# A router product of the next block moved between the two groups' down products

## The edit

In the PE program, while t + 2 < NB (t = 0 and 1), the router product of block t + 2 stands after the first three chunks of the first group's down products. The last chunk of the first group follows, and then all four chunks of the second group. For t = 2, where there is no router product, the order by chunks stays. VectorE takes up the logits (`block_logits`) before the two `mask_down`, where it did so after them.

```diff
@@ vector
                 if more:
+                    if t + 2 < NB:
+                        block_logits(t + 2)
                     for g in range(t * GPB, (t + 1) * GPB):
                         mask_down(g)
                     if t + 2 < NB:
-                        block_logits(t + 2)
                         top_two(logit_b)
                         pick(logit_b)
@@ tensor
             for t in range(NB - 1):
-                for k in range(K - 1):
-                    down_part(t * GPB, k)
-                    down_part(t * GPB + 1, k)
-                down_part(t * GPB, K - 1)
-                down_part(t * GPB + 1, K - 1)
                 if t + 2 < NB:
+                    for k in range(K - 1):
+                        down_part(t * GPB, k)
                     logits_product(t + 2)
+                    down_part(t * GPB, K - 1)
+                    for k in range(K):
+                        down_part(t * GPB + 1, k)
+                else:
+                    for k in range(K):
+                        down_part(t * GPB, k)
+                        down_part(t * GPB + 1, k)
                 base(t + 1, 0)
```

## The computation

```python
# layer 0: dense product + two experts of eight, chosen per token
base   = einsum('btd,od->bto', x, W)
logits = einsum('btd,ed->bte', x, Wr) + 5.0 * one_hot(language_ids)[:, None]
topw, topi = top_k(logits, 2)
gates  = sum(one_hot(topi, 8) * softmax(topw)[..., None], axis=-2)
h      = einsum('btd,erd->bter', x, A)
x      = x + base + 2.0 * einsum('bter,bte,eor->bto', h, gates, B)
# layer 1: a low-rank adapter, one of 64 for each sequence
Bx     = einsum('bni,bri->bnr', x, B1[adapter_ids])      # "down"
x      = x + einsum('bnr,bor->bno', Bx, A1[adapter_ids]) # "up"
```

## The kernel as it stood

| | before |
|---|---|
| median of 3 runs | 96.0 us (95.85 to 96.54) |
| the profiled execution: time, span | 96.64 us, 94.9 us |
| TensorE (PE) busy | 90.4 us, 95% of the span |
| VectorE (DVE) busy | 64.0 us, 67% |
| ScalarE (ACT) busy | 44.5 us, 47% |
| GpSimd (POOL) busy | 36.5 us, 38% |
| chain that ended last, by engine | PE 92%, DVE 3% |
| granted TensorE clock | 9 of 9 tenths in all 40 slices |

### Its profile

How to read it: one execution, slowest core, us unless ns; L and a number is a source line. 1 busy time by engine, 2 the same in 40 slices (tenths; PEclk the granted TensorE clock), 3 DMA queues, 4 the chain that set the end, 5 groups by cost and what they waited for, 6 DMA issues and landing times.

```text
span 94.9 us, 2230 instructions
## 1 busy us (share of the span) xinstructions
PE 90.4 (95%) x757; PEld 74.6 (79%) x757; DVE 64.0 (67%) x219; ACT 44.5 (47%) x89; POOL 36.5 (38%) x44
## 2 busy tenths in 40 slices
PE   4999999999999999999999999999999999999960
PEld 1499888788788888888878888887888897898850
DVE  4349899299778348998407879993440569892980
ACT  2671477262799892199193394970293200000200
POOL 5000866503998700699570009992008100000000
PEclk9999999999999999999999999999999999999999
DMA  1998999953132773843347491322125703241066
GB/s 22 355 336 202 325 368 372 359 140 70 35 105 71 183 240 77 284 166 106 79 111 193 113 382 27 109 55 63 43 66 192 268 0 130 91 160 68 0 224 218
DMA packets 15684, 15.21 MB, mean 160 GB/s; under 512 B 10424, under 2 KB 11704, under 8 KB 15288
## 3 DMA queue, kind: packets, MB, share of 16 engines
q1 hardware_dynamic: 14600, 11.63, 39.0%
q0 software_dynamic: 640, 2.10, 6.8%
q10 hardware_dynamic: 432, 1.33, 4.1%
HBM read 10.81 MB, written 4.24 MB: 159 GB/s over the span
## 4 chain that ended last, share of the span: by engine, by line
PE 92%; DVE 3%; DVEq 0%; issue 0%
PE main L751 16%; PE main L757 15%; PE main L763 15%; PE side L860 6%; PE main L778 4%; PE main L777 4%; PE main L779 4%; PE side L797 3%; PE side L888 3%; PE aw_ps L829 3%; PE aw_ps L827 3%; PE aw_ps L831 3%; PE aw_ps L812 3%; PE main L911 3%; DVE xs L623 3%; PE aw_ps L797 3%
## 5 line engine op out<-in xcount | busy, mean ns | idle before, releaser
L751 PE MATMUL main<-x_hi,w_hi 128*128 128x512 f32 (+1 forms) x64 | 17.4, 393 | 0.0
L757 PE MATMUL main<-x_hi,w_lo 128*128 128x512 f32 (+1 forms) x64 | 16.8, 385 | 0.0
L763 PE MATMUL main<-x_lo,w_hi 128*128 128x512 f32 (+1 forms) x64 | 16.8, 384 | 0.0
L352 POOL TENSOR_TENSOR x_lo<-xs,x_hi 128x512 fp32r<-128x512 f32 x12 | 15.3, 1295 | 0.9 <-ACT x_hi L392 0.9
L328 POOL TENSOR_TENSOR a_rest<-rows,a_hi 128x512 f32<-128x512 f32 x6 | 7.7, 1299 | 18.0 <-DVE gate_t L559 10.4
L757 PEld LDWEIGHTS main<-x_hi,w_lo 128*128 128x128 f32 x64 | 11.8, 188 | 2.6
L763 PEld LDWEIGHTS main<-x_lo,w_hi 128*128 128x128 f32 x64 | 11.8, 188 | 2.4
L751 PEld LDWEIGHTS main<-x_hi,w_hi 128*128 128x128 f32 x64 | 11.5, 188 | 2.7 <-issue 0.4
L580 DVE TENSOR_TENSOR xs<-main,xs 128x512 f32<-128x512 f32 x15 | 10.0, 684 | 2.9 <-PE main L779 2.8
L425 ACT ACTIVATE a_ops<-a_hi 64x512 fp32r<-64x512 f32 x12 | 7.6, 631 | 7.6 <-POOL a_rest L328 7.5
L451 ACT ACTIVATE down_ops<-down 64x128 fp32r<-64x128 f32 x24 | 7.4, 309 | 7.0 <-DVE down L595 6.6
(11 more groups left out here) (129 smaller groups left out, 144.9 us busy)
## 6 DMA issues: line engine op xcount, KB each, us to landing
out_t<-xs SPq DMA_DIRECT2D x16, 256.0 KB, 2.3
xs<-x_t SPq DMA_DIRECT2D x2, 1024.0 KB, 4.8
b1s<-b_t SPq DMA_DIRECT2D x64, 32.0 KB, 1.8
xs<-x_t SPq DMA_DIRECT2D x4, 256.0 KB, 4.2
ws<-w_t SPq DMA_DIRECT2D x4, 256.0 KB, 4.7
xs<-x_t ACTq DMA_DIRECT2D x1, 1024.0 KB, 8.2
gate_rows<-gate_rows_t SPq DMA_DIRECT2D x3, 256.0 KB
b0s<-b_t SPq DMA_DIRECT2D x1, 256.0 KB, 4.9
```

The costliest lines, as they stand in the source:

```text
L352: nc.gpsimd.tensor_tensor(x_lo[:, t % 2, c], xs[:, t, c], x_hi[:, t % 2, c].bitcast(F32), ALU.subtract).then_inc(x_lo_ready, 1)
L751: nc.tensor.matmul(out_ap, w_hi[:, c, k], x_hi[:, s, k, n], start=(k == 0), stop=False)
L757: nc.tensor.matmul(out_ap, w_lo[:, c, k], x_hi[:, s, k, n], start=False, stop=False)
L763: last = nc.tensor.matmul(out_ap, w_hi[:, c, k], x_lo[:, s, k, n], start=False, stop=False)
```

## Measured

Run time went down by 0.58%.

The changed kernel takes 95.82 us (median of 20 runs, 95.36 to 96.51); the kernel before took 96.36 us in 20 runs beside it (95.62 to 97.65). The ratio is 0.9942, 95% interval 0.992 to 0.9965: 0.58% or 0.56 us faster (0.54 us between the medians). Ratios are of fast runs, those at most 1.5% above the fastest of the same kernel, while medians are over all runs. The spread moved too: the fastest runs lie 0.26 us apart, the slowest 1.14 us. The profiled execution took 95.53 us, its span is 93.8 us.

The account below looks back on a forecast made before the run. TensorE was taken to bound the kernel where the change acts. Waiting saved at block 0 and added switches, -0.08 + 0.10 us, summed to about zero, so no change was forecast: 96.0 us, range 95.6 to 96.5.

Parts of the forecast that it names:

- can only win time in which the last chunk of the down products waits for VectorE's addition: Between router and down products: with no matmul added or removed, this wait was the only possible gain; extra switches could lose.
- 0.08 us as the most that waiting cost at block 0: Block 0's down products: 1.34 us against 1.26 at block 1, so waiting can have cost 0.08 us there.
- The wait is hardly there: Block 1's down products: VectorE's addition ends at 46.51 us, 0.22 us before three quarters of the products are over.
- the added switches: Two more switches between router and down products per seam, put at 0.05 us a seam, 0.10 in the sum.
- TensorE bounds the kernel: From the down products of the chain that ended last, TensorE runs through its matmuls without a break.
- The masks' later place: Behind the seam, masks after logits: gate halves end at 56.5 us for 55.76, wanted at 57.61, leaving 1.1 us slack.
- VectorE's idle 2.76 us falling ahead of the masks and growing: Behind one seam: idle grows by 2 us, passes the slack by 0.9 us, 96.9 us; slower by over 1%: chance 0.06.

## Afterwards

### Why the prediction was wrong

The prediction was no change at 96.0 us, range 95.6 to 96.5. The changed kernel took 95.82 us, which lies in that range, but against the kernel before, run beside it at 96.36 us, it is faster, ratio 0.9942 (0.992 to 0.9965). That the time fell near the forecast was luck: the 96.0 us were the median of three runs, 0.36 us below the median of the twenty.

**The main cause.** At block 0 TensorE reached the second group's down products before that group's adapter rows (`b1s`) had landed. In the trace of the kernel before, the last of the rows landed at 24.98 us, and the first matmul that needs them started at 25.07 us, some 0.14 us late. In the old order the second group's first chunk came right behind the first group's first chunk, four matmuls in, 0.17 us after the start of the down products. In the new order the router product (0.87 us) and the first group stand before it, and it comes after 1.4 us. Three runs carry this. With the change at block 0 alone the ratio was 0.9945 (0.9915 to 0.9974), as much as the whole gain. With the loads of the two groups swapped in the changed kernel, so that the late rows are the ones wanted first, it was 1.0009 (0.9963 to 1.0054), and the profile showed TensorE idle for 0.51 us until `b1s` landed. And in the old order without need of those rows, 96.06 us against 96.43, ratio 0.997 (0.9936 to 1.0005), which by itself would not prove it.

**The step that failed** is that the change "can only win time in which the last chunk of the down products waits for VectorE's addition". It took the one wait that the diff's wording suggests and left out the others at the head of `down_part`, where the adapter rows are waited for too. Nothing in the busy shares gave it away: matmul records of 226 ns cover a short stop. It stood in the count of records, 8 to 13 in a tenth of a microsecond up to 25.3 us and 20 from there, and in SyncE's row, whose issuing ended at 23.62 us.

**Reading 0.08 us as the most that waiting cost at block 0** was wrong in kind as well. It came from one execution (1.34 us there against 1.26 at block 1) that happened to start the down products late, at 24.76 us, and the 1.26 us hold a wait themselves (below). The wait at block 0 runs from TensorE's arrival to the landing, and both move from one execution to the next. In the seven traces of this case with the loads in their usual order (one of each kernel) the last row landed between 23.33 and 25.24 us, and the down products began between 23.86 and 24.76. In another execution with the old order at block 0 (the change at block 1 alone) TensorE was there at 23.86, stood for 1.11 us by the profile until the rows had landed at 25.24, and left the seam (down and router products) at 27.30, later than the late starter's 27.05. So an early start was lost in the wait, while the new order left the seam at 25.95 to 26.19 us in the traces that had it and the loads as they were. An estimate from those seven traces, all put in the old order (the second group's turn 0.17 us after the start, the restart 0.09 us after the landing): no wait in two of them, 0.1 to 1.3 us in the other five, 0.5 us on average. That is how a seam that is 0.20 us shorter in the pair of traces can go with 0.56 us by the ratio.

**"The wait is hardly there" for the last chunk** was off as well. It spread 64 records evenly over 1.26 us and put the last quarter at 46.73, after the addition's end at 46.51. Counted by time in the kernel before, the records start fast and thin out once (window; busy sum; busy time and records of the down products alone; clock; DMA):

```profile
46.30:46.40 0.10, 0.10 (x21) 1.00 0.19 41
46.40:46.50 0.10, 0.10 (x20) 1.00 0.04 8
46.50:46.60 0.10, 0.10 (x18) 1.00 0.13 33
46.60:46.70 0.10, 0.10 (x16) 1.00 0.54 123
46.70:46.80 0.10, 0.10 (x13) 1.00 0.50 113
46.80:46.90 0.10, 0.10 (x16) 1.00 0.16 31
```

The first 48 started by 46.5 us, 0.8 us after the first, and the flow thins just there: the last chunk's first record starts at 46.56, 0.055 us after the addition's end. The traces show the same 0.054 or 0.055 us in all twelve seams in the old order where the adapter rows held nothing up, so it is the addition that the last chunk waited for. With the change the same products take 0.53 + 0.62 or 0.61 us in two pieces, 1.15 in the place of 1.26. So the change wins some 0.11 us at block 1, net of the added switches, which had been put at 0.05 us a seam. At block 0 it wins as much where the rows have landed in time; in the trace of the kernel before the rows' stop had already carried the last chunk past its addition (ended at 25.56 us), and the seam's whole 0.20 us go back to that stop and the slow restart behind it. With the change at block 1 alone the kernel's ratio was 0.9979 (0.9941 to 1.0016), which agrees with 0.11 us and does not prove it; that size is shown by the traces only.

**What held.** TensorE bounds the kernel from the seams on: from the third seam to its last matmul both kernels need 22.38 us. The masks' later place cost nothing, and VectorE's order was off the path: with the new order on TensorE alone the ratio was 0.994 (0.9903 to 0.9977). The rival, VectorE's idle 2.76 us falling ahead of the masks and growing, did not come about.

The Trainium skill's "DMA: Bandwidth & Descriptors" has it under "Rules for kernel authors" that a DMA should be issued early and its semaphore waited on late, with compute between. These runs agree: with the wait moved behind the router product 95.82 us, with the loads swapped so that it comes first again 96.65 us. What stays open is how the 0.56 us divide over the runs between the adapter rows and the last chunk: the interval of each part is as wide as the part.

### What to carry to other kernels

When products that must all be done are put in another order, list every semaphore at the head of each, and compare its arrival with the time at which the engine gets there; a load that is issued late in a long row is the one to look for. Take such a wait from several executions, for it grows as the engine gets there earlier or the load lands later. A like stretch of the kernel that serves as the measure without a wait can hold a wait of its own. A short stop in a stream of small matmuls is seen in the number of records in a slice, not in the busy time.

### What the runs showed of the hardware

- A matmul of 64 columns of float32 in a tile of 32 columns has two records of 226 ns, yet 40 such records follow one another in 0.62 us. Busy time over short stretches therefore hides a stop of 0.1 to 0.2 us.
- The profile can name the wrong releaser for a wait on several semaphores. In the trace with the change at block 1 alone it put 1.11 us to VectorE's addition, which had ended 0.66 us before the restart; with the loads swapped it named the DMA.
- SyncE took 9.82 to 11.28 us to issue the 16 loads in executions with the same instructions there, and the last of these loads landed between 23.33 and 25.24 us.
- The matmuls of the first product (128x136, float32) followed one another at 0.23 us at first and at 0.12 us later, with the granted clock at 1.00 throughout. The switch came at 7.0 us in the trace of the kernel before and at 5.4 us in that of the changed kernel, and the first `base` started 0.77 us apart.
